# Last four layers of an eight-layer model: another order of the work within one round

### What does this kernel compute?

```
x = x + ssm(norm(x))      # gates, a linear recurrence over time (scan), tanh, projection, a norm of its own, gamma/beta
x = x + ffn(norm(x))      # down(silu(gate(x)) * up(x)), hidden size 384       (FFN1)
x = x + rwkv(norm(x))     # time mixing: keys, values, receptance; wkv; W_output
x = x + ffn(norm(x))      # same weights as the first feed-forward             (FFN2)

# wkv, per feature, over time: a quotient of two decayed sums
#   (e_past * A[t-1] + e_own * v[t]) / (e_past * Z[t-1] + e_own),  times sigmoid(r)
```

### What was edited?

Nothing is computed otherwise; only the order changes. TensorE: the output projection comes after the gates of the state-space layer and FFN1's gate and up matmuls; "post" and "variance2" of the state-space layer come between the chunks of FFN2's. ScalarE: the table load at the start of a round is dropped, square2 comes after FFN2's first silu, roots2 directly after the table load and ahead of the exponentials of the time mixing ("weights"); the denominator's reciprocal ("invert") comes in the next round after the four norms' roots. VectorE: the state-space layer's end and FFN1's addition come ahead of the sums; the quotient comes in the next round after the mixes, and the addition of the time mixing after FFN1's hidden products. The bank rotation follows the new order of TensorE.

```diff
 # TensorE (and the same order in uses(), which hands out the banks)
-            if live(rnd, OUT):
-                wkv_projected(rnd - OUT)
             if on[SSM]:
                 gates(b[SSM])
             if on[FFN1]:
                 gates_and_ups(FFN1, b[FFN1])
+            if live(rnd, OUT):
+                wkv_projected(rnd - OUT)
             if on[RWKV]:
                 time_mixed(b[RWKV])
             if on[SSM]:
                 pre(b[SSM])
             if on[FFN2]:
-                gates_and_ups(FFN2, b[FFN2])
+                gates_and_ups(FFN2, b[FFN2], range(1))
             if on[SSM]:
                 post(b[SSM])
+            if on[FFN2]:
+                gates_and_ups(FFN2, b[FFN2], range(1, 2))
+            if on[SSM]:
+                variance2(b[SSM])
+            if on[FFN2]:
+                gates_and_ups(FFN2, b[FFN2], range(2, HC))
             if on[FFN1]:
                 downs(FFN1, b[FFN1])
-            if on[SSM]:
-                variance2(b[SSM])
             if on[FFN2]:
                 downs(FFN2, b[FFN2])
 # ScalarE
-            if rnd:
-                act.preload_act_table_set("natural_log_exp_and_others")
...
                 if on[layer]:
                     roots(layer, b[layer])
+            if live(rnd, OUT):
+                invert(rnd - OUT)
             act.preload_act_table_set("silu_and_others")
...
             if on[FFN2]:
-                silu(FFN2, b[FFN2])
+                silu(FFN2, b[FFN2], range(1))
+            if on[SSM]:
+                square2(b[SSM])
+            if on[FFN2]:
+                silu(FFN2, b[FFN2], range(1, HC))
             act.preload_act_table_set("natural_log_exp_and_others")
+            if on[SSM]:
+                roots2(b[SSM])
             if on[RWKV]:
                 weights(b[RWKV])
-            if on[SSM]:
-                square2(b[SSM])
-                roots2(b[SSM])
-            if on[RWKV]:
-                invert(b[RWKV])
 # VectorE
             if live(rnd, OUT):
-                add_wkv(rnd - OUT)
+                quotient(rnd - OUT)
             if on[SSM]:
                 states(b[SSM])
             if on[FFN1]:
                 hidden(FFN1, b[FFN1])
+            if live(rnd, OUT):
+                add_wkv(rnd - OUT)
             if on[RWKV]:
                 exponents_of(b[RWKV])
             if on[FFN2]:
                 hidden(FFN2, b[FFN2])
-            if on[RWKV]:
-                sums(b[RWKV])
+            if on[SSM]:
+                add_ssm(b[SSM])
             if on[FFN1]:
                 add_down(FFN1, b[FFN1])
             if on[RWKV]:
+                sums(b[RWKV])
                 numerator(b[RWKV])
-            if on[SSM]:
-                add_ssm(b[SSM])
-            if on[RWKV]:
-                quotient(b[RWKV])
             if on[FFN2]:
                 add_down(FFN2, b[FFN2])
```

More of the change, by code:

```diff
@@ L200, in uses @@
                 order += [(what, layer, b[layer]) for layer in (SSM, RWKV, FFN1, FFN2) if on(layer)]
-            if live(rnd, OUT):
-                order.append(("wkv_out", rnd - OUT))
             if on(SSM):
@@ L206, in uses @@
                 order += [(what, FFN1, b[FFN1], c) for c in range(HC) for what in ("gate", "up")]
+            if live(rnd, OUT):
+                order.append(("wkv_out", rnd - OUT))
             if on(RWKV):
@@ L210, in uses @@
                 order.append(("pre", b[SSM]))
[L211 to L214, removed]
+            for c in range(HC):
+                if on(FFN2):
+                    order += [(what, FFN2, b[FFN2], c) for what in ("gate", "up")]
+                if on(SSM) and c < 2:
+                    order.append((("post", "variance2")[c], b[SSM]))
             if on(FFN1):
                 order.append(("down", FFN1, b[FFN1]))
-            if on(SSM):
-                order.append(("variance2", b[SSM]))
             if on(FFN2):
@@ L314, in variance2, with gates_and_ups @@
             pe.matmul(bank, s.avg, r2, start=True, stop=True).then_inc(var2_ready, 1)
-        def gates_and_ups(layer, b):
+        def gates_and_ups(layer, b, parts=range(HC)):
             pe.wait_ge(normed[layer], ONE + b + 1)
-            for c in range(HC):
+            for c in parts:
                 pe.matmul(take("gate", layer, b, c), s.wgate[:, P * c:P * c + P], xn[layer],
@@ L418, in keep_gates, with silu @@
             act.activation(bx, bank[64:64 + S, :], ACT.Identity, bias=half_b[2], scale=0.5).then_inc(bx_kept, 1)
-        def silu(layer, b):
-            for c in range(HC):
+        def silu(layer, b, parts=range(HC)):
+            for c in parts:
                 act.wait_ge(gate_ready[layer], ONE + HC * b + c + 1)
```

### What does the profiler show before the change?

How to read it: one execution, slowest core, us unless ns; L and a number is a source line. 1 busy time by engine, 2 the same in 40 slices (tenths; PEclk the granted TensorE clock), 3 DMA queues, 4 the chain that set the end, 5 groups by cost and what they waited for, 6 DMA issues and landing times. The chain is left out here.

```text
span 2352.9 us, 63159 instructions
## 1 busy us (share of the span) xinstructions
PE 1894.7 (81%) x26600; PEld 1106.5 (47%) x26600; DVE 1426.5 (61%) x2469; ACT 1014.5 (43%) x1757; POOL 694.1 (30%) x619
## 2 busy tenths in 40 slices
PE   6999999999618836889889898889870881779886
PEld 2333333332407613677667677667750770333332
DVE  2667667665224316888878888888623330377674
ACT  2566666666203314444444444344320330566664
POOL 1000000000051144555646655565305115021110
PEclk7999999999759957999999999999975995789998
DMA  4000000000112110000000000000011111000000
GB/s 172 1 1 1 1 1 1 1 1 1 72 45 54 45 36 1 17 21 17 17 18 17 13 17 23 12 17 20 19 73 36 53 49 40 1 0 5 9 5 18
DMA packets 38101, 55.96 MB, mean 24 GB/s; under 512 B 9040, under 2 KB 31696, under 8 KB 37328
## 3 DMA queue, kind: packets, MB, share of 16 engines
q1 hardware_dynamic: 30576, 34.32, 4.7%
q0 software_dynamic: 7264, 17.84, 2.6%
HBM read 25.90 MB, written 15.73 MB: 18 GB/s over the span
## 5 line engine op out<-in xcount | busy, mean ns | idle before, releaser
L944 DVE TENSOR_REDUCE work<-psum 128x1 f32<-128x512 f32 x512 | 329.2, 686 | 159.5 <-PE psum L807 150.7
L897 ACT ACTIVATE work<-psum 128x512 f32<-128x512 f32 x512 | 277.9, 595 | 198.9 <-PE psum L815 198.8
L807 PE MATMUL psum<-work 32*128 32x512 f32 x1024 | 315.2, 661 | 0.8 <-ACT work L888 0.8
L815 PE MATMUL psum<-work 32*128 32x512 f32 x1024 | 310.3, 639 | 0.0
L1406 ACT ACTIVATE work<-psum 128x512 f32<-128x512 f32 x128 | 76.6, 598 | 246.6 <-PE psum L1165 246.2
L1165 PE MATMUL psum<-xn,w 128*128 128x256 f32 x512 | 148.3, 414 | 34.0 <-DVE work L1599 26.2
L807 PEld LDWEIGHTS psum<-work 32*128 32x128 f32 x1024 | 100.3, 188 | 159.6 <-DVE work L944 117.7
L1516 POOL TENSOR_TENSOR work<-work,w 128x512 f32<-128x512 f32 x128 | 139.9, 1093 | 116.3 <-DVE work L1595 110.6
L1526 POOL TENSOR_TENSOR work<-work 64x512 f32<-64x512 f32 x128 | 162.6, 1270 | 19.7 <-PE psum L1187 11.8
L787 POOL TENSOR_TENSOR work<-work 128x512 f32<-128x512 f32 x16 | 20.4, 1274 | 487.5 <-ACT work L880 487.5
L825 PE MATMUL psum<-work 128*32 128x512 f32 x1024 | 136.4, 604 | 3.5 <-ACT work L897 3.5
(11 more groups left out here) (291 smaller groups left out, 3975.4 us busy)
## 6 DMA issues: line engine op xcount, KB each, us to landing
sq<-work SPq DMA_DIRECT2D x320, 32.0 KB
work<-expert_w SPq DMA_DIRECT2D x2, 4120.0 KB, 13.1
work<-moe_in SPq DMA_DIRECT2D x48, 128.0 KB, 2.4
moe_out<-work POOLq DMA_DIRECT2D x48, 128.0 KB, 2.5
w<-weights SPq DMA_DIRECT2D x1, 3421.0 KB, 12.9
moe_in<-sq POOLq DMA_DIRECT2D x6, 512.0 KB, 11.5
x<-x_in SPq DMA_DIRECT2D x1, 2048.0 KB, 7.8
out<-x SPq DMA_DIRECT2D x8, 256.0 KB, 2.0
```

The lines of the kernel that those rows point to most:

```text
L807: pe.matmul(bank_of("max", n), qop[rows(r), Q % 3, qt * P:(qt + 1) * P], kop[rows(r), Q // 4 % 2, Q // 2 % 2, :], start=True, stop=True, t ...
L815: pe.matmul(bank_of("exp", n), kop[rows(r), Q // 4 % 2, Q // 2 % 2, kt * P:(kt + 1) * P], qop[rows(r), Q % 3, :], start=True, stop=True, t ...
L897: act.activation(E[:, kt % 2, r, :], bank_of("exp", n), ACT.Exp).then_inc(exped, 1)
L944: dve.tensor_reduce(mrow[:, Q % 2, qt, 32 * r + MAX_ROW:32 * r + MAX_ROW + 1], bank_of("max", n), AX.X, ALU.max).then_inc(maxed, 1)
```

### How long did it take before?

| | |
|---|---|
| time, median of 3 | 2356.13 us |
| profiled execution: its own time | 2354.5 us |
| profiled execution: span of the core | 2352.9 us |
| span, PE / DVE / ACT / POOL busy | 1894.7 / 1426.5 / 1014.5 / 694.1 us |
| last four layers | from about 2010 us to the end of the span |
| stretch 2200 to 2230 us: PE / DVE / ACT / POOL busy | 26.42 / 24.36 / 18.41 / 6.09 us of 30 |
| granted TensorE clock in that stretch | 0.98 of full |
| operations of the tail on VectorE | 128x512 product or sum about 0.69 us; scans 1.2 us (L575, L586) and 2.17 us (L591) |
| wkv denominator on GpSimd | L388 1.63 us, L390 1.89 us |

### What was predicted before the run?

The limit was to move from TensorE's wait for x to VectorE; full intervals 8.7 us, the two before 8, first rounds 1.5, last four nothing, sum 18 us: 2338 us, range 2329 to 2348.

### Faster or slower?

New time over old: 0.9958, so close to no change.

| | before | after |
|---|---|---|
| time, median (5 runs each) | 2356.13 us | 2346.25 us |
| ratio to before, 95% interval | | 0.9958 [0.9943, 0.9972] |
| profiled execution: own time / span | 2354.5 / 2352.9 us | 2347.61 / 2345.0 us |
| first norm's variance matmul of the tail to FFN1's first gate matmul of round 8 | 262.5 us | 249.3 us |
| from there to the end of the span | 81.8 us | 84.4 us |

The change gives 9.9 us, where 18 had been forecast. The two profiled executions entered the last four layers at times 2.8 us apart (2008.63 and 2011.39), ahead of everything that the change touches; the tail alone went from 344.3 to 333.6 us, 10.7 less: 13.2 won up to round 8, 2.6 lost after it.

A forecast was written before the change was run, and what follows sets the result against it.

The forecast's parts named there:

- The length of a full round: Full round counted from FFN1's first gate matmul: 34.5 us instead of 37.38, 2.9 less, VectorE becoming the limit.
- the 0.6 us allowed for gaps: In the new full round's sum: about 0.6 us for gaps in VectorE's otherwise unbroken chain.
- The two intervals ahead of the full rounds: The two intervals without FFN2's matmuls: from 32.6 and 33.4 us to about 29, 8 us won.
- The three full intervals: Three full-round intervals, each 2.9 us shorter: 8.7 us won.
- The account of the old round: Old full round of 37.38 us: 36 matmuls of 0.86 us, 31.0 in all, and TensorE idle 3.39 us.
- The last four rounds: Nothing in sum: output projection waits for the quotient, holding keys up about 1.2 us; last but one wins as much.
- The first rounds: The first rounds of the tail: about 1.5 us won.
- The way to the other side: Quotient, reciprocal and keys' bank each stall TensorE 1 to 2 us every round, clock falls: 2363 us; slower 0.03.

### Why was the prediction right in its mechanism and half right in its sum?

**The main cause of the measured gain.** Before, TensorE stood idle 3.39 us in every full round until the state-space layer's addition to x had ended, because VectorE took that addition only after the sums and the numerator of the time mixing. Behind this wait the clock was low (granted 0.84 over 2190 to 2201 us), and six matmuls took 6.95 us instead of 5.15. The change puts the addition first, and takes the reciprocal that waits for those sums out of ScalarE's way. Full rounds fell from 37.38 to 34.43 us where the clock held, and the two intervals before them from 32.6 and 33.4 to 28.1 and 29.8. Of the 2.95 us won in such a full round about 1.8 are, as an estimate, the slow matmuls that are gone, and about 1.1 the order of the work; no run separates the two (that would take extra matmuls in the waits of the kernel before). The time fell from 2356.13 to 2346.25 us. Neither half does it alone: with only the addition moved the kernel took 1.0015 times the time before, because ScalarE then waited 5.22 us for the denominator with the next round's squares behind it; with only the reciprocal and quotient moved it took 1.0027 times, with the 3.39 us wait as it was.

**The total.** 2338 us were forecast, in a range of 2329 to 2348, and 2346.25 measured, 8 us above the forecast and near the upper end. Up to the first gate of round 8, 18.2 us of gain were forecast and 13.2 measured; from there to the end none, and 2.6 us were lost. The terms follow.

**The length of a full round: right.** It was forecast at 34.5 us, set by VectorE, and measured at 34.43. Single terms were off by more and cancelled: the numerator took 4.3 us instead of 3.7, beside GpSimd's additions, and of the 0.6 us allowed for gaps little was used, so the agreement to 0.1 us is in part luck. That VectorE sets it was shown by cutting its two numerator products from 512 to 16 columns: each full round became 1.15 us shorter (33.28), and TensorE's wait for VectorE shrank by the same 1.15 us (2.44 to 1.29).

**The two intervals ahead of the full rounds: right.** 8 us were forecast; 4.5 and 3.6 were measured.

**The three full intervals: 8.7 us forecast, 5.8 measured.** This is the step that failed most. The sum priced every matmul at 0.86 us, and the fall of TensorE's clock stood only in the case for the other side. The account of the old round had the same hole: 31.0 us of matmuls and 3.39 us of wait leave 3.0 of the 37.38 us unnamed, of which 1.8 were the slow matmuls behind the wait. In round 4, after waits of 2.76 and 0.74 us, the granted clock was 0.74 in the stretch and four matmuls took 3.0 us more; that interval was 37.45 us, no gain at all. With extra matmuls of constants placed at the long waits, the interval was 34.33 us and the whole kernel took 0.9921 of the time before instead of 0.9958.

**The last four rounds: nothing forecast in sum, 2.6 us lost.** The mechanism, keys held up by the output projection and this by the quotient, was seen, but sized at 1.2 us. In the traces the keys of round 9 started 34.9 us after FFN1's first gate of round 8, against 29.3 before: 5.5 us later. Of these 3.8 are the slow clock, since with the waits filled it was 31.1; the other 1.7 stand against the 1.2 forecast. Behind the keys 2.9 us were won back. The cause in the change is shown: from round 8 to the end the tail took 84.4 us with the whole change and 84.2 with the quotient moved alone, but 81.2 with the addition moved alone and 81.8 before.

**The first rounds: 1.5 us forecast, none measured,** and the step from round 7 to 8, left out of the sum, lost 0.4: its first gate matmuls ran slowly in part, and with the waits filled, where they did not, the step was 32.9 us instead of 34.05. In round 1 FFN1's addition now stands behind the state-space layer's, so that two center matmuls are still to be done once both have ended, where before there was one.

**The way to the other side** (a stall of 1 to 2 us in every round by quotient and banks, with a falling clock) came true in one part only: the clock fell, at FFN1's gates in rounds 4, 7 and 8 and at the output projection in rounds 9 and 10. With the long waits filled the kernel took 8.7 us less than the changed one, 18.6 less than before, about the 18 us that had been forecast at full clock. That the two meet is partly luck: with the waits filled the clock still fell in rounds 6, 7 and 11, and by the traces 15.5 us were won up to round 8 and 2.5 after it, where 18 and none had been forecast. The banks stalled nothing in the full rounds but the one variance matmul that waits for FFN2's addition.

What stays open: why round 4 and not round 5 of the changed kernel fell to the lower clock, and why with the waits filled rounds 6 and 7 did instead. The waits of rounds 4 and 5 differ little (3.5 and 3.0 us in sum). Open is also how much the kernel before would have won, in the old order, by extra matmuls in its waits. That the clock falls to half, 1.2 from 2.4 GHz, is what the Trainium skill says too, "TensorE: Matmul & The Clock Gate", section "What's actually happening"; the starts 0.86 and 1.71 us apart agree.

### What carries over to other kernels?

When several layers share in-order engines, look at how long a finished input waits for its turn in another engine's queue, and move first what the next round needs; but whatever waits for the work that was put off must leave the queues too, or it blocks them in its place. After such a move work out the round again by the engine that is the next limit. Price the short waits that stay on TensorE twice, once as time and once as matmuls at half speed after them, and look at the rounds at the end of the pipeline, where the work that hid a latency is missing.

### What did the hardware show that was not expected?

VectorE and GpSimd held each other up. With GpSimd idle, a 128x512 sum of two SBUF tiles took 0.69 us on VectorE (L604 in the changed kernel); while GpSimd was adding, the same form took 1.40 us (L601) and 1.52 us (L602), and a product of 16 columns took 0.89 us and ended with GpSimd's instruction. In the last rounds, where GpSimd has no L382, L602 took 0.68 us. GpSimd's addition L382 took 1.49 us beside VectorE's products in the changed kernel and 1.06 in the one with the short products. The Trainium skill, "SBUF — State Buffer", section "Who interferes with whom", says that a VectorE instruction with two SBUF inputs contends with a GpSimd instruction that reads SBUF, and that the contention is an exclusive lock on a shared port pair; the trace agrees (the product of 16 columns ended at 2177.63, GpSimd's instruction at 2177.60). The changed kernel, VectorE and GpSimd:

```profile
2217.99 1.89 POOL L393 TENSOR_TENSOR work<-work 128x512 f32<-128x512 f32 x1
2219.03 1.40 DVE L601 TENSOR_TENSOR work<-work 128x512 f32<-128x512 f32 x1
2219.84 1.49 POOL L382 TENSOR_TENSOR x<-x,w 128x512 f32<-128x512 f32 x1
2220.35 1.52 DVE L602 TENSOR_TENSOR work<-work 128x512 f32<-128x512 f32 x1
2221.91 0.69 DVE L604 TENSOR_TENSOR work<-work 128x512 f32<-128x512 f32 x1
```

On a chain that VectorE sets, GpSimd's work is therefore not free: with the products cut to 16 columns, the sum after them (L604) went from 0.69 to 1.42 us.

A table load on ScalarE took 1.28 us, and the activation after it started 0.01 to 0.03 us later; the one that the change drops had stood in front of work that waited anyway: in the kernel without it in which only the reciprocal and the quotient had moved, full rounds took 37.7 to 38.0 us, no less than the 37.38 before.
